# Reordering ScalarE's and VectorE's steps in the attention waves

### What does this kernel compute?

```python
scores = jnp.einsum('bhqd,bhkd->bhqk', q, k) * scale
mask = (i[None, :] > i[:, None]) | (i[:, None] - i[None, :] >= WINDOW)
scores = jnp.where(mask[None, None], -jnp.inf, scores)
sink_col = jnp.broadcast_to(sinks[None, :, None, None], (Bq, H, Tq, 1))
combined = jnp.concatenate([scores, sink_col], axis=-1)
probs = jax.nn.softmax(combined, axis=-1)[..., :-1]
out = jnp.einsum('bhqk,bhkd->bhqd', probs, v)
...
x = x + attn(xn) + ffn(xn)
```

### What does the change do?

The bodies of ScalarE's and VectorE's wave loops are cut into functions, with the same instructions and the same waits, and called in another order. ScalarE went, wave by wave, through exponentials, scaling, `pt_h`, `ost_h`; now it goes scaling(w), `ost_h`(w-1), `pt_h`(w), exponentials(w+1). VectorE went through maxima, reciprocal, `pt_l`, `ost_l`; now it goes `pt_l`(w), reciprocal(w+1), `ost_l`(w), maxima(w+2). The blocks begin and end without overlap into their neighbours. TensorE's program is untouched. The removed lines are the loops shown above; the diff is cut to what is added.

```diff
                         mk[("wp", gec)] = q1w.inc(eng.dma_start(
                             out=wp_l[gec % 2][:, boff:boff + w],
                             in_=ld_[ec * 128:(ec + 1) * 128, c0:c0 + w]), gec % 2)
...
+            def s_exp(wi):
+                wp = wi % 2
+                p_sb = p_sb2[wp]; smt = smt2[wp]
+                eng.wait_ge(v1m, wi + 1)
+                if wi >= 2:
+                    eng.wait_ge(t1p, wi - 1)
+                for h4 in range(4):
+                    eng.activation(out=p_sb[:, h4 * 384:(h4 + 1) * 384],
+                                   in_=p1q[wp][:, h4 * 512:h4 * 512 + 384],
+                                   func=AF.Exp, bias=smt[:, 4 + h4:5 + h4],
+                                   scale=c.c125[:],
+                                   accum_out=smt[:, 8 + h4:9 + h4])
+                eng.drain()
+                eng.activation(out=smt[:, 12:16], in_=smt[:, 12:16],
+                               func=AF.Exp, bias=0.0,
+                               scale=1.0).then_inc(s1x, 1)
+
+            def s_pnorm(wi):
+                wp = wi % 2
+                p_sb = p_sb2[wp]; smt = smt2[wp]
+                eng.wait_ge(v1d, wi + 1)
+                for h4 in range(4):
+                    ii = eng.activation(out=p_sb[:, h4 * 384:(h4 + 1) * 384],
+                                        in_=p_sb[:, h4 * 384:(h4 + 1) * 384],
+                                        func=AF.Copy, bias=0.0,
+                                        scale=smt[:, 20 + h4:21 + h4])
+                    if h4 == 3:
+                        ii.then_inc(s1n, 1)
+
+            def s_pth(wi):
+                wp = wi % 2
+                pt_h = pt_h2[wp]
+                eng.wait_ge(t1p, wi + 1)
+                for kc in range(3):
+                    ii = eng.activation(out=pt_h[:, kc * 512:(kc + 1) * 512],
+                                        in_=p1q[wp][:, (kc + 1) * 512:(kc + 2) * 512],
+                                        func=AF.Copy,
+                                        bias=0.0, scale=1.0)
+                    if kc == 2:
+                        ii.then_inc(s1h, 1)
+
+            def s_ohi(wi):
+                wp = wi % 2
+                tch, w = wi // 8, wi % 8
+                eng.wait_ge(t1v, wi + 1)
+                if tch >= 2 and w == 0:
+                    q1o.wait(eng, mk[("osp", tch - 2)])
+                orow = (w % 2) * 64
+                u_ = w // 2
+                eng.activation(out=ost_h[tch % 2][orow:orow + 64, u_ * 512:(u_ + 1) * 512],
+                               in_=p1q[wp][orow:orow + 64, 0:512], func=AF.Copy,
+                               bias=0.0, scale=1.0).then_inc(s1o, 1)
+
+            s_exp(sc * 32)
+            for wv in range(sc * 32, sc * 32 + 32):
+                s_pnorm(wv)
+                if wv - 1 >= sc * 32:
+                    s_ohi(wv - 1)
+                s_pth(wv)
+                if wv + 1 < sc * 32 + 32:
+                    s_exp(wv + 1)
+            s_ohi(sc * 32 + 31)
         eng.activation(out=c.dum[:, 0:1], in_=c.u_t[:], func=AF.Copy, bias=0.0,
                        scale=0.0).then_inc(c.phz, 1)
 
@@ -652,54 +671,75 @@
                             ii = eng.tensor_sub(out=dl, in0=src, in1=dh)
                             if jj == 3:
                                 ii.then_inc(v1r, 1)
...
+            def v_rownm(wi):
+                wp = wi % 2
+                smt = smt2[wp]
+                w = wi % 8
+                eng.wait_ge(t1s, wi + 1)
+                if wi >= 2:
+                    eng.wait_ge(s1x, wi - 1)
+                sc3 = p1q[wp][:].rearrange("p (g x) -> p g x", g=4)
+                eng.tensor_reduce(out=smt[:, 0:4], in_=sc3[:, :, 0:384],
+                                  axis=AX, op=OP.max)
+                eng.drain()
+                eng.tensor_scalar(out=smt[:, 4:8], in0=smt[:, 0:4],
+                                  scalar1=-0.125, scalar2=None, op0=OP.mult)
+                eng.drain()
+                eng.tensor_tensor(out=smt[:, 4:8], in0=smt[:, 4:8],
+                                  in1=c.nsink[:, w * 4:w * 4 + 4],
+                                  op=OP.min)
+                eng.drain()
+                eng.tensor_sub(out=smt[:, 12:16], in0=smt[:, 4:8],
+                               in1=c.nsink[:, w * 4:w * 4 + 4]).then_inc(v1m, 1)
+
+            def v_denom(wi):
+                wp = wi % 2
+                smt = smt2[wp]
+                eng.wait_ge(s1x, wi + 1)
+                if wi >= 2:
+                    eng.wait_ge(s1n, wi - 1)
+                eng.tensor_add(out=smt[:, 16:20], in0=smt[:, 8:12],
+                               in1=smt[:, 12:16])
+                eng.drain()
+                eng.reciprocal(out=smt[:, 20:24],
+                               in_=smt[:, 16:20]).then_inc(v1d, 1)
+
+            def v_ptl(wi):
+                wp = wi % 2
+                pt_h = pt_h2[wp]; pt_l = pt_l2[wp]
+                eng.wait_ge(t1p, wi + 1)
+                eng.wait_ge(s1h, wi + 1)
+                for kc in range(3):
+                    ii = eng.tensor_sub(out=pt_l[:, kc * 512:(kc + 1) * 512],
+                                        in0=p1q[wp][:, (kc + 1) * 512:(kc + 2) * 512],
+                                        in1=pt_h[:, kc * 512:(kc + 1) * 512])
+                    if kc == 2:
+                        ii.then_inc(v1l, 1)
+
+            def v_olo(wi):
+                wp = wi % 2
+                tch, w = wi // 8, wi % 8
+                eng.wait_ge(t1v, wi + 1)
+                eng.wait_ge(s1o, wi + 1)
+                if tch >= 2 and w == 0:
+                    q1o.wait(eng, mk[("osp", tch - 2)])
+                orow = (w % 2) * 64
+                u_ = w // 2
+                eng.tensor_sub(out=ost_l[tch % 2][orow:orow + 64, u_ * 512:(u_ + 1) * 512],
+                               in0=p1q[wp][orow:orow + 64, 0:512],
+                               in1=ost_h[tch % 2][orow:orow + 64, u_ * 512:(u_ + 1) * 512]
+                               ).then_inc(v1o, 1)
+
+            v_rownm(sc * 32)
+            v_denom(sc * 32)
+            v_rownm(sc * 32 + 1)
+            for wv in range(sc * 32, sc * 32 + 32):
+                v_ptl(wv)
+                if wv + 1 < sc * 32 + 32:
+                    v_denom(wv + 1)
+                v_olo(wv)
+                if wv + 2 < sc * 32 + 32:
+                    v_rownm(wv + 2)
         q1o.wait(eng, mk[("osp", TCN - 2)])
         q1o.wait(eng, mk[("osp", TCN - 1)])
         q1n.wait(eng, mk[("xn", SCN - 1)])
```

More of the change, by code:

```diff
@@ L536, in _ @@
                             in_=ld_[ec * 128:(ec + 1) * 128, c0:c0 + w]), gec % 2)
[L537 to L579, removed]
@@ L654, in _ @@
                                 ii.then_inc(v1r, 1)
[L655 to L702, removed]
```

### What does the profiler show before the change?

One profiled execution on the slowest core, in us unless ns is written; L12 is line 12 of the kernel. 1 busy time (PEld: TensorE's weight loads), 2 busy tenths in 40 slices (PEclk: granted clock), 3 DMA queues, 4 the chain that ended last, 5 costly groups with the idle time before them and its releaser, 6 DMA issues.

```text
span 11041.4 us, 80970 instructions; the slowest of 8 cores (10945.5 to 11041.4 us)
## 1 busy us (share of the span) xinstructions
PE 6335.1 (57%) x26738; PEld 2870.5 (26%) x26738; DVE 3044.4 (28%) x4411; ACT 2189.9 (20%) x3834; POOL 1167.0 (11%) x1481
## 2 busy tenths in 40 slices
PE   0137555755575557554992003999999244427548
PEld 0122222222232222222441001444444122203213
DVE  4852221222122212221112222333333066600000
ACT  0000232023202320232001222222222311131220
POOL 0000000000000000000000113333333300030220
PEclk9667667866786678666996556999999666658769
DMA  8441001200120012002225665333332245538557
GB/s 269 127 111 56 14 4 49 58 12 4 49 60 10 4 49 60 10 5 87 80 76 183 236 233 183 112 112 112 112 114 97 86 119 126 125 99 160 121 128 143
DMA packets 1131870, 1048.14 MB, mean 95 GB/s; under 512 B 798786, under 2 KB 922307, under 8 KB 1088195
## 3 DMA queue, kind: packets, MB, share of 16 engines
q1 hardware_dynamic: 873412, 497.58, 18.4%
q10 hardware_dynamic: 230400, 344.04, 10.4%
q0 software_dynamic: 27648, 201.34, 5.0%
HBM read 824.68 MB, written 218.10 MB: 94 GB/s over the span
## 4 chain that ended last, share of the span: by engine, by line
PE 45%; DMA 19%; DVE 12%; ACT 11%; DVEq 5%; issue 5%; SPq 1%; ACTq 1%; POOLq 1%; POOL 0%
PE p L1228 8%; PE p L1230 8%; DMA wdp<-wdT 6%; PE p L1478 6%; ACT p_sb L547 3%; DMA zqf<-zq_sp 3%; ACT p_sb L558 2%; DVEq L667 2%; DVE pt_l L688 2%; PE p L968 2%; PE p L970 2%; PE p L969 2%; PE p1qA L745 2%; ACT pt_h L566 2%; PE p1qA L746 2%
## 5 line engine op out<-in xcount | busy, mean ns | idle before, releaser
L1228 PE MATMUL p<-wgq,xqf 128*128 128x512 bf16 x4096 | 1554.8, 380 | 113.3 <-POOL dum L1119 113.3
L1230 PE MATMUL p<-wuq,xqf 128*128 128x512 bf16 x4096 | 1554.6, 380 | 0.0
L1478 PE MATMUL p<-wdq,zqf 128*128 128x512 bf16 x4096 | 980.5, 403 | 636.4 <-POOL dum L1396 549.1
L1478 PEld LDWEIGHTS p<-wdq,zqf 128*128 128x128 bf16 x4096 | 413.0, 102 | 1200.3 <-issue 778.7
L939 POOL DMA_DIRECT2D wsb<-wgT x64 | 33.9, 530 | 5380.7 <-DVE dum L708 4408.0
L1228 PEld LDWEIGHTS p<-wgq,xqf 128*128 128x128 bf16 x4096 | 401.2, 98 | 603.4 <-issue 123.2
L1230 PEld LDWEIGHTS p<-wuq,xqf 128*128 128x128 bf16 x4096 | 401.2, 98 | 482.8 <-issue 2.5
L1393 POOL TENSOR_TENSOR wdq<-sd 128x512 bf16<-128x512 f32 x256 | 322.7, 1261 | 1886.3 <-ACT sd L1359 1886.3
L745 PE MATMUL p1qA<-xnh_s,wp_h 128*128 128x512 bf16 x1024 | 402.3, 393 | 192.9 <-issue 84.5
L1464 PE MATMUL p3t<-idb_t,zqp 128*128 128x128 bf16 x1024 | 119.4, 309 | 682.8 <-DVE zqp L1423 365.7
L1206 PE MATMUL p<-ws 128*3 128x1 f32 x2 | 0.2, 164 | 852.6 <-DVE dum L1130 852.6
(11 more groups left out here) (221 smaller groups left out, 9647.6 us busy)
## 6 DMA issues: line engine op xcount, KB each, us to landing
zqf<-zq_sp SPq DMA_DIRECT2D x48, 2048.0 KB, 14.1
wsb<-wgT POOLq DMA_DIRECT2D x64, 1024.0 KB, 6.1
wsb<-wuT POOLq DMA_DIRECT2D x64, 1024.0 KB, 6.1
wsb<-wdT POOLq DMA_DIRECT2D x64, 1024.0 KB, 6.2
wgp<-wgT ACTq DMA_DIRECT2D x256, 256.0 KB, 2.8
wup<-wuT ACTq DMA_DIRECT2D x256, 256.0 KB, 3.1
z_sp<-zt SPq DMA_DIRECT2D x256, 256.0 KB, 2.0
zp<-z_sp SPq DMA_DIRECT2D x64, 1024.0 KB, 5.6
```

Source lines behind the costliest of these rows:

```text
L1228: eng.matmul(pg[:], lt, wgq[ib % 2][:, ec * 512:(ec + 1) * 512], start=(ec == 0), stop=(ec == 15))
L1230: ii = eng.matmul(pu[:], lt, wuq[ib % 2][:, ec * 512:(ec + 1) * 512], start=(ec == 0), stop=(ec == 15))
L1478: ii = eng.matmul(p3[idx % 2][:], lt, wdq[:, ic * 512:(ic + 1) * 512], start=(ic == 0), stop=(ic == 63))
```

### What were the times without the change?

| what | value |
|---|---|
| time, two runs | 11017.15 and 11127.33 us, median 11072.24 us |
| time of the profiled execution | 11042.93 us |
| its span, slowest core | 11041.4 us |
| busy, TensorE matmuls | 6335.1 us (57%) |
| busy, VectorE | 3044.4 us (28%) |
| busy, ScalarE | 2189.9 us (20%) |
| 1530 to 1830 us (waves only): TensorE, VectorE, ScalarE busy | 163.16, 75.01, 103.70 us of 300 us |
| the same stretch: granted TensorE clock | 0.67 |

### What was expected?

Bound: each wave's ring of dependent steps. New ring 2.13 + 1.53 + 5.15 + 2.89 + 1.57 + 4.03 = 17.3 us against 20.69, saving 3.4 us in 124 waves, about 420 us: 10650 us, range 10540 to 10760.

### Faster or slower?

The edit saved 4.0% of the run time.

The changed kernel takes 0.9595 of the time of the kernel before, with a 95% interval of 0.9535 to 0.9655: 4.05% less, or about 447 us of the 11042.93 us of the profiled execution before (interval 381 to 513 us). A second comparison on another occasion gave 0.9647 (0.9547 to 0.9747). The forecast was 10650 us from 11072.24, a ratio of 0.962.

A forecast was written before the change was run, and what follows sets the result against it.

The forecast's parts named there:

- one closed ring of dependent steps: In the waves: each wave's dependent steps close on themselves, 20.69 us from one output eviction to the next, no engine full.
- the scores of wave w+2 come onto the ring: TensorE, ahead of the transposes of w+1: scores need the output of wave w gone, adding 5.15 us to the ring.
- the probability-times-V (PV) matmuls leave the ring: TensorE in each wave: PV ends within the new 17.3 us ring, just ahead of the ost_h that waits for it.
- 1.57 + 4.03 + 2.13 = 7.73 us: Ring pieces in each wave: pt_h 1.57, exponentials and reciprocal 4.03, scaling 2.13 us.
- 3.4 us a wave in 124 waves: Waves: 20.69 less 17.3 us saved in 31 of each block's 32 waves, about 420 us in all.
- The rival in which the transposes drop to half their rate: TensorE: transposes 2.8 us longer, all scores at lower clock, 0.9 more; ring 21.0, time about 11110 us; slower: chance 0.02.
- The scores, forecast at 5.15 us: TensorE's score matmuls in each wave: 5.15 us of the new ring, part of them at the lower clock.

### Why was the prediction right, and where it missed?

The main cause of the outcome: a wave was one closed ring of dependent steps across TensorE, VectorE and ScalarE, 20.48 us long with no engine over 60% busy, and the change took the row maxima of the next wave out of it (and the exponentials with them), so that the ring is 17.3 us. With only the maxima moved ahead the waves took the same 17.3 us and the kernel 0.966 of its old time, against 0.965 for the whole change in the same comparison.

The forecast of 10650 us, a ratio of 0.962, is inside the measured 0.9535 to 0.9655. Step by step:

- That the order of VectorE's and ScalarE's steps bounds the waves, and not an engine's work: right. Over nearly 24 waves matmuls were busy for 270 us of 488 before and 273 us of 407 after.
- That the scores of wave w+2 come onto the ring, behind ost_l of wave w and ahead of the transposes: right. With one of every four score matmuls issued twice, a wave of the changed kernel grew by 1.7 us on average, and that of the kernel before by nothing.
- That the probability-times-V (PV) matmuls leave the ring, which then runs through the exponentials and the scaling, with PV ending just ahead of the output eviction that waits for it: wrong. In one wave of the changed kernel the scaling ends at 1609.88 and the output eviction ost_h starts at 1610.35, after 0.47 us of waiting for the last PV matmul; in the first block on core 7 that wait was 0.15 to 0.86 us in all waves but one and the last. The way through pt_l and PV is the longer one, 7.74 us from pt_h, against 7.27 through exponentials, reciprocal and scaling. The forecast had added up 1.57 + 4.03 + 2.13 = 7.73 us for the latter: the exponentials overlap the last piece of pt_h, and the 4.03 us from exponentials to scaling measured 3.69. The sum came right by the wrong branch: the two differ by half a microsecond, and that it did was luck.
- That the shorter ring has the exponentials right behind pt_h, which takes ScalarE's new order too: not needed. The forecast did not ask what either engine's reordering brings alone. With only the maxima moved ahead on VectorE, the exponentials come after the output eviction and are still done before the scores end, and the ring is the same. ScalarE's new order brings only the blocks' ends, 8.7 us each (416.3 against 407.6 us for 24 waves), 35 us in all.
- 3.4 us a wave in 124 waves: the ring was forecast at 17.3 us and measured 17.27 to 17.49, but 20.69 us for the wave before was one long wave; the average is 20.48, so the saving was 3.2 us. It was made up by something not forecast: the last wave of each block has no scores ahead of its transposes and takes 10.4 us. Together 422 us against the 420 forecast, two misses that by luck offset each other.
- The rival in which the transposes drop to half their rate (5.6 us): it did not come, and the rows of before already spoke against it. There the transposes took 2.79 us at a granted clock of 0.52 (core 4, 1797.12 to 1799.95 us), so they ran at the lower clock already; in the changed kernel they took 2.82 us at 0.50. The scores, forecast at 5.15 us, took 4.9 to 5.4 us in most waves of the first block, so the clock moved the result little.

### What carries over to other kernels?

When no engine is full, write the wave out as a ring of releases and look for steps that wait only for their place in an engine's program; the new period is the longest ring that is left, so sum every branch of it, and not only the one from which something was taken. Move one step at a time: here one move on one engine gave nearly all, and the same engine's other move, the output's low half (ost_l) behind the next reciprocal, costs 4.5 us a wave (21.8 against 17.3) while ScalarE keeps its old order. The first and last rounds of a pipelined loop are rows of their own in the sum.

### What did the runs show of the hardware?

A wave's length changes with the clock that its matmuls get. Two stretches, each inside one wave, changed kernel, core 7, granted clock third from the end:

```profile
1463.00:1480.00 17.00, 11.24 (x37) 5.10 (x36) 5.16 (x10) 6.93 (x18) 0.00 (x0) 0.69 0.00 0
1481.00:1499.00 18.00, 12.35 (x38) 5.37 (x37) 5.17 (x10) 7.12 (x17) 0.00 (x0) 0.50 0.00 1
```

Most waves of this block take 17.06 to 17.18 us, but four in a row took 17.75, 18.48, 16.75 and 18.26. The second of them, from 1481.22 us on, ran throughout at 0.50, the lower of the two levels (1.2 and 2.4 GHz), with the same instructions and the same gaps. The 16.75 us wave behind it had most of its scores at the higher level and took 4.3 us for them, in place of 6.1. Before, the maxima, exponentials and scaling that ran beside the scores hid this: all averages there are 20.47 to 20.49 us, and single waves differ by some tenths. The Trainium skill (TensorE: Matmul & The Clock Gate, "HAM oscillation — how this bites in real kernels") says that waits between bursts of matmuls can let the clock fall again and again. The traces agree. In the wave of the changed kernel shown above, the granted clock rose to 1.00 as the transposes ended, fell to 0.50 by the time PV began, rose to 1.00 at the end of PV, and fell again in the middle of the scores. With VectorE's new order and ScalarE's old one, TensorE stood idle for 5.17 us in place of 1.6 ahead of the scores; in the wave shown the clock was 1.00 up to 1617.5 us and 0.50 from 1618.0 us on, still within the idle stretch, and the scores from 1620.13 us on all ran at it, in 6.00 us. That the longer idle stretch is the cause is read from this, and no run varied it alone.
